# Issuing the stores of y from GpSimd's queue instead of SyncE's in a fused attention and quantised feed-forward kernel

## The diff under test

The store of each y moves from SyncE's program to GpSimd's, directly behind the sum of that y and z. GpSimd waits for its own sum (`y_done`) and issues the store on its queue. SyncE's queue keeps the transposes and loads in their order, without the stores and without the waits for `y_done`. The last tile's store stays on ScalarE's queue, with a semaphore of its own.

```diff
--- before.py
+++ after.py
@@ -163,6 +163,7 @@
         weight_in = [sem(f"weight_in{k}") for k in range(NC)]
         kt_in = [sem(f"kt_in{n}") for n in range(NU)]
         x_in_sem = [sem(f"x_in{j}") for j in range(NT)]
+        last_stored = sem("last_stored")
         stored = [sem(f"stored{i}") for i in range(4)]
 
         item_done = sem("item_done")
@@ -282,9 +283,6 @@
             def load_w(k):
                 sp.dma_start(w_raw[:, k:k + 1, :], w_rows[:, k:k + 1, :]).then_inc(weight_in[k], 16)
 
-            def store_y(b, i):
-                sp.dma_start(out_rows[:, bass.ds(NT * b + i, 1), :], y[:, i % 4:i % 4 + 1, :]).then_inc(stored[i % 4], 16)
-
             def transpose_u(b, i):
                 if by_tensor_u(b, i):
                     return
@@ -306,10 +304,6 @@
                 sp.wait_ge(w_tern_done, 2 * k + 2)
                 sp.dma_start(w_t[:, 2 * NC * k:2 * NC * k + 2 * NC, :], w_tern[:, 2 * k:2 * k + 2, :].rearrange("p k i -> p (k i)"),
                              transpose=True).then_inc(wt_in[k], 16)
-
-            def store(b, i):
-                sp.wait_ge(y_done, NT * b + i + 1)
-                store_y(b, i)
 
             def batch(b, last):
                 for s in range(NT):
@@ -333,22 +327,14 @@
                             sp.wait_ge(kt_lo_done[s], NC * b + NC)
                             for n in range(NC * s, NC * s + NC):
                                 load_kt(b + 1, n)
-                    if b and s < 2:
-                        store(b - 1, NT - 2 + s)
-                    if s >= 4 and not held(b, s - 4):
-                        store(b, s - 4)
                 if not last:
                     transpose_u(b, NT - 1)
                     transpose_q(b, NT - 2)
-                    store(b, NT - 4)
                     transpose_q(b, NT - 1)
-                    store(b, NT - 3)
                 else:
                     transpose_u(b, NT - 2)
                     transpose_q(b, NT - 4)
                     transpose_q(b, NT - 3)
-                    for i in range(1, NT - 1):
-                        store(b, i)
 
             for n in range(NC):
                 load_kt(0, n)
@@ -364,7 +350,8 @@
             for b in range(B):
                 batch(b, b == B - 1)
             for i in range(4):
-                sp.wait_ge(stored[i], 16 * B * NT // 4)
+                sp.wait_ge(stored[i], 16 * (B * NT // 4 - (i == 3)))
+            sp.wait_ge(last_stored, 16)
 
 
         @block.tensor
@@ -740,7 +727,7 @@
                     quantise(b, NT - 2)
                     quantise(b, NT - 1)
                     act.wait_ge(last_y_done, 1)
-                    act.dma_start(out_rows[:, NT * B - 1:NT * B, :], y[:, (NT - 1) % 4:(NT - 1) % 4 + 1, :]).then_inc(stored[(NT - 1) % 4], 16)
+                    act.dma_start(out_rows[:, NT * B - 1:NT * B, :], y[:, (NT - 1) % 4:(NT - 1) % 4 + 1, :]).then_inc(last_stored, 16)
                 else:
                     item(b + 1, 0)
                     item(b + 1, 1)
@@ -1067,6 +1054,10 @@
                 pool.wait_ge(z_done, NT * b + i + 1)
                 nc.gpsimd.tensor_tensor(y[:, i % 4, :], y[:, i % 4, :], z[:, (NT * b + i) % RING, :], ALU.add).then_inc(y_done, 1)
 
+            def store(b, i):
+                pool.wait_ge(y_done, NT * b + i + 1)
+                pool.dma_start(out_rows[:, bass.ds(NT * b + i, 1), :], y[:, i % 4:i % 4 + 1, :]).then_inc(stored[i % 4], 16)
+
             def thresholds():
                 pool.wait_ge(w_abs_done, NC)
                 nc.gpsimd.tensor_scalar(w_scale[:], w_abs[:], 1.0 / D, QMIN, ALU.mult, ALU.max).then_inc(w_scale_done, 1)
@@ -1085,9 +1076,11 @@
                     z_scale(b, s)
                     if b and s == 0:
                         add_z(b - 1, NT - 2)
+                        store(b - 1, NT - 2)
                         mask_item(b, 4)
                     if b and s == 1:
                         add_z(b - 1, NT - 1)
+                        store(b - 1, NT - 1)
                     if s + STATS_AHEAD < NT:
                         norm(b, s + STATS_AHEAD)
                     elif s >= NT - 4 and not last:
@@ -1100,6 +1093,7 @@
                         below(s)
                     if s >= 4 and not held(b, s - 4):
                         add_z(b, s - 4)
+                        store(b, s - 4)
                     if not last:
                         for n in UNITS[s]:
                             if n not in DVE_UNITS:
@@ -1110,14 +1104,18 @@
                 if last:
                     for i in range(1, NT - 4):
                         add_z(b, i)
+                        store(b, i)
                 add_z(b, NT - 4)
+                store(b, NT - 4)
                 if not last:
                     mask_item(b + 1, 1)
                 add_z(b, NT - 3)
+                store(b, NT - 3)
                 if not last:
                     mask_item(b + 1, 2)
                 else:
                     add_z(b, NT - 2)
+                    store(b, NT - 2)
 
             nc.gpsimd.memset(minus_half[:], -0.5).then_inc(pool_const, 1)
             nc.gpsimd.memset(minus_one[:], -1.0).then_inc(pool_const, 1)
```

## What the kernel has to compute

```python
# x (4, 1024, 512), ctx (4, 1024, 512), weight (512, 512), all float32
def _L0_xattn_ref(Q, K):
    scores = jnp.einsum('btd,bsd->bts', K, K)
    scores = scores * jnp.tril(jnp.ones((Lq, Lq)))[None, :, :]
    return Q + jnp.einsum('bts,bsd->btd', scores, Q)

def _L0_ffn_ref(x, weight):
    xh = x @ H                       # H: 512 x 512 Hadamard matrix / sqrt(512)
    xq = _quantize_activations(xh)   # 4 bits, one scale per row
    wq = _ternary_quantize_ste(weight)
    return jnp.einsum('bsi,oi->bso', xq, wq)

x = x + _L0_xattn_ref(_layernorm(x), ctx_1024)      # z in the kernel
x = x + _L0_ffn_ref(_layernorm(x), L0_ffn_weight)   # y = z + ffn
```

## The kernel as it stood

| | |
|---|---|
| median of 3 runs | 278.16 us (277.8 to 278.19) |
| the profiled execution, its own time | 277.41 us |
| its span | 275.6 us |
| busy: TensorE (PE) | 266.5 us, 97% |
| busy: VectorE (DVE), ScalarE (ACT), GpSimd (POOL) | 205.0, 182.8, 157.7 us |
| POOL's idle time just before z_var (L1060) | 87.7 us, over 32 times |
| chain that ended last | PE 85%, DMA 3%, issue 3%, ACT, DVE and POOL 2% each |
| SyncE's queue waiting for y at its stores (L286) | 23.2 us in 12 waits, the longest 6.8 |
| stores of y from SyncE's queue | 31 of 256 KB, median 3.1 us from issue to landing |

### One profiled run, no edit

One profiled execution on the slowest core, in us unless ns is written; L12 is line 12 of the kernel. 1 busy time (PEld: TensorE's weight loads), 2 busy tenths in 40 slices (PEclk: granted clock), 3 DMA queues, 4 the chain that ended last, 5 costly groups with the idle time before them and its releaser, 6 DMA issues.

```text
span 275.6 us, 4580 instructions
## 1 busy us (share of the span) xinstructions
PE 266.5 (97%) x1425; PEld 208.8 (76%) x1425; DVE 205.0 (74%) x427; ACT 182.8 (66%) x324; POOL 157.7 (57%) x317
## 2 busy tenths in 40 slices
PE   7999999999999999999999999999999999999982
PEld 3988897677777887677788888767777788777741
DVE  2888989796876778696887767778687677765484
ACT  3669789767458458967646458877745845976650
POOL 0566992966875353496683563287587535341065
PEclk9999999999999999999999999999999999999999
DMA  7990779346535964456862990655853323336434
GB/s 220 368 384 10 210 151 158 73 117 197 139 87 161 218 216 98 96 133 149 125 148 73 278 280 19 109 114 143 190 125 87 90 46 76 58 59 131 80 106 179
DMA packets 66024, 39.30 MB, mean 143 GB/s; under 512 B 52816, under 2 KB 53200, under 8 KB 66000
## 3 DMA queue, kind: packets, MB, share of 16 engines
q1 hardware_dynamic: 65424, 38.35, 56.0%
q10 hardware_dynamic: 576, 0.66, 0.8%
HBM read 18.02 MB, written 8.39 MB: 96 GB/s over the span
## 4 chain that ended last, share of the span: by engine, by line
PE 85%; DMA 3%; issue 3%; ACT 2%; DVE 2%; POOL 2%; POOLq 0%; SPq 0%; ACTq 0%
PE ps_item L388 32%; PE ps_att L428 31%; PE ps_had L452 9%; PE ps_ffn L474 8%; POOL y L1068 2%; DMA ut<-uh 2%; DMA qt<-q 2%; PE ps_had L388 2%; PE ps_ffn L396 1%; PE ps_item L404 1%; ACT v L622 1%; PE ps_item L411 1%; PE ps_item L409 1%; DVE x_lo L815 1%; ACT x_hi L589 1%
## 5 line engine op out<-in xcount | busy, mean ns | idle before, releaser
L428 PE MATMUL ps_att<-x_hi,a_hi 128*128 128x512 f32 x144 | 58.5, 407 | 0.0
L428 PE MATMUL ps_att<-x_hi,a_lo 128*128 128x512 f32 x144 | 57.8, 401 | 0.0
L428 PE MATMUL ps_att<-x_lo,a_hi 128*128 128x512 f32 x144 | 56.8, 395 | 0.0
L1060 POOL TENSOR_SCALAR z_var<-z_sq 128x1 f32<-128x1 f32 x32 | 6.4, 201 | 87.7 <-ACT junk L601 87.4
L585 ACT ACTIVATE a_hi<-ps_item,rstd 128x512 fp32r<-128x512 f32 (+3 forms) x46 | 26.2, 577 | 39.4 <-DVE ps_item L793 31.7
L1068 POOL TENSOR_TENSOR y<-y,z 128x512 f32<-128x512 f32 x31 | 42.4, 1371 | 2.1 <-DVE y L856 2.1
L388 PE MATMUL ps_item<-kt_hi 128*128 128x512 f32 (+3 forms) x172 | 40.7, 358 | 0.0
L388 PE MATMUL ps_item<-kt_hi,kt_lo 128*128 128x512 f32 (+3 forms) x172 | 37.6, 340 | 0.0
L388 PE MATMUL ps_item<-kt_lo,kt_hi 128*128 128x512 f32 (+3 forms) x172 | 37.5, 340 | 0.0
L800 DVE SCALAR_TENSOR_TENSOR a_lo<-ps_item,rstd,a_hi 128x512 fp32r<-128x512 f32 (+3 forms) x46 | 27.8, 609 | 9.7 <-ACT a_hi L585 9.3
L452 PE MATMUL ps_had<-had_h,ut 128*128 128x256 f16 x256 | 33.5, 274 | 1.3 <-ACT ut L614 0.7
(11 more groups left out here) (82 smaller groups left out, 470.3 us busy)
## 6 DMA issues: line engine op xcount, KB each, us to landing
kt_raw<-ctx_dram SPq DMA_DIRECT2D x32, 256.0 KB, 5.3
x_raw<-x_dram SPq DMA_DIRECT2D x31, 256.0 KB, 3.3
out_dram<-y SPq DMA_DIRECT2D x31, 256.0 KB, 3.1
w_raw<-weight_dram SPq DMA_DIRECT2D x4, 256.0 KB, 7.2
ut<-uh SPq DMA_TRANSPOSE x31, 3.9
qt<-q SPq DMA_TRANSPOSE x30, 2.5
x_raw<-x_dram ACTq DMA_DIRECT2D x1, 256.0 KB, 4.1
out_dram<-y ACTq DMA_DIRECT2D x1, 256.0 KB, 2.1
```

The lines of the kernel that those rows point to most:

```text
L428: last = nc.tensor.matmul(ps_att[i % 2][:], l[:, at:at + P], r[:, j, :], start=(n == 0), stop=(n == 3 * i + 2))
L1060: nc.gpsimd.tensor_scalar(z_var[:, at], z_sq[:, at], 1.0 / (D * LIFT * LIFT), EPS / (LIFT * LIFT), ALU.mult, ALU.add).then_inc(z_var_done, 1)
```

## Expected

TensorE was taken to bound 50 to 255 us, GpSimd's sums and issues the end. 278.16 us plus 2.6 at the end less 0.4 in the middle (net 2.2) gave about 280.3 us, range 278.0 to 282.4.

## Timing with the edit

Change in run time: +2.1%.

| | before | changed |
|---|---|---|
| median | 278.18 us (277.8 to 279.54, 4 runs) | 283.72 us (282.67 to 285.09, 4 runs) |
| ratio to before | | 1.0212 (95%: 1.0179 to 1.0246) |
| span of the profiled execution | 275.6 us | 282.8 us |

The profiled execution of the changed kernel took 285.09 us, the slowest of its four; so its trace shows 7.2 us of loss where the medians show 5.5. The first fence is the windows of the changed kernel, with the middle and the end as in the earlier trace rows (the end is 7 us longer here); the columns are the same.

The account below looks back on a forecast made before the run.

Parts of the forecast that it names:

- its sum: Whole kernel: 278.16 us plus 2.6 us at the end less 0.4 us in the middle, about 280.3 us.
- The direction: Whole kernel: the change makes it slower, chance 0.76; faster had 0.14, within 0.2% 0.10.
- The end: After 262.88 us: store issues between GpSimd's six last sums make the last sum end later, taken as 2.6 us.
- The mis-sized term: Behind the last sum at the kernel's end: no added time in the forecast's total.
- GpSimd's issue: GpSimd's time per store: 0.42 us plus 0.1 for its wait, or as long as a sum, 1.27 us.
- the two outcomes: Last sum at the end: 1.1 us later with issues as on SyncE's queue, 4.4 us with issues of 1.27 us.
- The middle: From 50 to 255 us: TensorE sets the pace; freeing SyncE's queue can bring about 1 us, counted as 0.4 gained.

Follow-up runs that it names:

- another with the same middle: The changed kernel with the last six stores (tiles 1 to 6 of the last batch) issued from SyncE's queue again; 280.93 us, ratio 1.0098.
- a fill: Kernel before, stores on SyncE's queue, but behind each sum GpSimd waits for it and fills 128x640 words of an unused tile; 279.25 us, ratio 1.0033.

## Review

### Why the prediction was wrong: more than half of the loss was not in its sum

The change puts each store of y on GpSimd's queue behind the sum of y and z. The prediction was 280.3 us, 2.2 us slower; measured were 283.72 us, 5.5 us slower, outside its range. The direction was right and half of its mechanism, too.

- **The end: right in mechanism, too small.** It said that the six sums of the last batch, which GpSimd makes at the very end, would be spread by the issues between them, for 2.6 us. They were: they started 2.1 to 2.3 us apart, where they had been back to back but for two waits for VectorE, and the last ended 2.55 us later. The end as a whole, from the last tile's z on, took 18.7 us instead of 15.1. The mis-sized term is what comes behind the last sum, which was counted as nothing and measured 1.0 us: the last store landed 2.6 us behind the last sum, as before, but GpSimd, which now issued it, ended its closing instruction (a drain) only 1.3 us behind that landing, where SyncE, the last to close before, had ended its own 0.3 us behind it. With these six stores alone back on SyncE's queue the end took 15.3 us, and the time fell from 1.0212 to 1.0098 of the kernel before, about 3.2 us: this is the larger part of the loss in the medians (half of it in the trace of the change, 3.6 of 7.2 us), and it is shown.
- **GpSimd's issue: rightly bounded, and the middle of the bounds by luck.** No row had its price. It was taken between 0.52 and 1.27 us, and the sum took the middle of the two outcomes, 1.1 and 4.4 us, as 2.6 (it is 2.75). Wait and issue together took 0.93 us in the main loop and 0.86 at the end, near the middle of the bounds, which nothing in the traces of before had said. The Trainium skill (Advanced Engine Details and Errata, "DGE: Hardware vs Software") puts a GpSimd DMA's first byte at about 1 us against 600 ns, an estimate of 0.4 us more. The fastest store landed 2.3 us after its issue, and 2.0 before, which agrees in size; the median went the other way, 2.9 and 3.1 us, and so did the last store of the kernel, 2.3 and 2.5 us.
- **The middle: the step that failed.** It said that TensorE sets the pace there with 1.2 us of idle time, that GpSimd has room for the issues, and that a freed SyncE queue could only help: -0.4 us. TensorE's idle time between 50 and 255 us rose to 4.4 us in one trace and 2.9 in another with the same middle, almost all of it waits for a transposed q (0.6 us before, 4.2 and 2.6 after). The step took the stores for a burden on the transposes behind them in the queue. It overlooked that the queue's order also kept each store behind the transpose ahead of it: in SyncE's queue no store was issued less than 1.2 us behind a transpose of q. On a queue of its own the store leaves with the transpose and moves beside it: of 30 transposes of q, 2 took over 2.6 us before, and 15 after the change.
- **Which of two causes it is.** The stores also pushed GpSimd's split of ctx onto VectorE's, whose instruction then took up to 2.1 us instead of 0.68. The Trainium skill (SBUF — State Buffer, "Who interferes with whom") says that a VectorE instruction with two inputs from SBUF and a GpSimd instruction that reads SBUF exclude each other; the trace agrees, as VectorE's split ended 0.55 us behind GpSimd's when both had started within 0.1 us. This was my first explanation, and it doesn't hold by itself. With GpSimd kept as busy by other work that reads SBUF, and the stores left on SyncE's queue, the same meetings occurred (0.89 us in the median, up to 1.77), but TensorE idled 1.0 us in the middle, no more than before. With the stores on GpSimd's queue but most of them out of the transposes' way (behind the split, and behind the masks at the batch end), and the last six on SyncE's queue, the time was 1.0016 of before (0.9982 to 1.0049), and the stretch from the first transpose of q to the last tile's z was 0.2 us longer than before, where the change had made it 3.5 us longer. The transposes themselves say the same: in the five kernels with stores on GpSimd's queue, each of the 38 transposes of q with a store issued between 0.2 us before and 0.7 us behind it took 2.9 us or more; of the other 112, 16 took over 2.6 us.
- **What follows.** The measured loss has two causes: at the end, GpSimd's waits and issues between the last sums and its late closing (about 3.2 us), and in the middle, stores that move beside the transposes of q and make TensorE wait for them (the rest, 2 to 3 us). The Trainium skill (DMA: Bandwidth & Descriptors, "SWDGE vs HWDGE vs iDMA") says that each DMA engine takes turns between the queues that software and hardware descriptors feed; the trace agrees in that a transpose with a store issued 0.5 us behind it landed in 2.9 us instead of 2.5.
- **Open.** Whether the meetings with VectorE's split add to the middle's loss once the transposes are slow was not separated: moving the store behind the split took away the meetings and half of the slow transposes at once (TensorE's idle time fell from 4.4 to 2.2 us). Some transposes of q take 3.3 to 4.4 us with no store near, before the change too; two of TensorE's five waits for q after the change, 1.1 of 4.2 us, were for such, and their cause was not tried. Nor was it tried by itself what the loads and other transposes do that leave SyncE's queue without stores between them; they left it so as well in the kernel whose middle lost only 0.2 us.

### What to carry to other kernels

A queue's order is also a protection: here a store that stood behind a transpose in its queue left 1.2 us or more after it, and on a queue of its own it left with it and slowed it. Before a DMA is moved, look at which transfers it will then run beside and whether TensorE waits for them, and not only at the wait that the move removes. And at the end of a kernel a wait and an issue on the engine of the last chain count unless another wait hides them, however idle that engine is on average, and so does the time in which that engine closes; leave the issue there to an engine that has nothing else to do.

### What the runs showed of the hardware that was not expected

- A store of 256 KB issued by GpSimd takes 0.56 to 0.78 us of that engine, and the wait for its own sum ahead of it 0.30 us; the same wait ahead of a fill cost 0.06 us.
- VectorE's two-operand split that started while GpSimd was issuing a store (126.93 us, the issue from 126.55 to 127.18) did not get through ahead of GpSimd's next instruction but ended 0.56 us behind it, after 2.14 us. When it started during a fill of GpSimd instead, it took its 0.68 us, and GpSimd's split was the one held up (1.65 us instead of 1.29).
- A DMA transpose of q mostly lands in 2.4 to 2.5 us. With a 256 KB store issued on GpSimd's queue 0.4 to 0.7 us behind it, it took 2.9 us; with one issued between 0.2 us before and 0.3 us behind it, 3.2 to 4.7 us. What comes late is its end: in one meeting with a store 0.5 us behind, the last packet of data started 1.9 us behind the transpose's issue, as without a store, but the last of its 4-byte packets 2.6 us behind instead of 2.1.
- GpSimd's closing drain ended 0.1 us behind its last work in kernels where it issued no store, 2.1 us behind its last sum where it had issued all stores but the last six, and 3.1 us behind its last issue where it issued those, too.
